# Graph attention with a residual normalization: the exponential, the shifts and the store of a block one quarter later

**Profiler page.** The page is one execution under the profiler, slowest core; times in us unless marked ns, Lnnn a source line. Parts: engine busy times, 40 slices in busy tenths (PEclk is TensorE's granted clock), DMA queues, the critical chain, the costliest instruction groups (busy, mean ns, idle before and its releaser), DMA issues.

```text
span 642.4 us, 21024 instructions
## 1 busy us (share of the span) xinstructions
PE 546.4 (85%) x8455; PEld 522.8 (81%) x8455; DVE 568.3 (88%) x916; ACT 545.0 (85%) x951; POOL 54.4 (8%) x38
## 2 busy tenths in 40 slices
PE   4995755989979978997899789979998989997991
PEld 2464655989979978997899789879998989997991
DVE  3567999898898999899989999899989998989983
ACT  1578398987899979999799979997999799989952
POOL 2017572000000000000000000000000000001000
PEclk9999697999979989998999899989999889998996
DMA  7765577897769877877977687678976989512000
GB/s 247 245 183 148 164 190 207 213 181 116 182 182 194 206 174 164 206 189 168 218 202 190 166 197 187 177 165 201 213 196 177 177 194 193 103 31 66 4 2 33
DMA packets 122391, 106.81 MB, mean 166 GB/s; under 512 B 72632, under 2 KB 85432, under 8 KB 122300
## 3 DMA queue, kind: packets, MB, share of 16 engines
q1 hardware_dynamic: 118080, 101.28, 67.3%
q10 hardware_dynamic: 4224, 4.19, 2.0%
HBM read 84.41 MB, written 4.26 MB: 138 GB/s over the span
## 4 chain that ended last, share of the span: by engine, by line
issue 84%; PE 5%; ACT 4%; DVE 3%; DMA 2%; POOL 1%; SPq 0%; POOLq 0%; ACTq 0%; DVEq 0%
ACT sgn L492 2%; PE acc L424 2%; DVE store_parts L826 1%; DMA bits<-in_x 1%; PE acc L387 1%; DMA mask<-adj_by 1%; ACT store_parts L562 1%; PE tb L402 1%; POOL store_parts L354 1%; PE acc L445 1%; PE acc L402 0%; POOL scratch L354 0%; DVE bits L677 0%; DVE mask L653 0%; ACT y L536 0%
## 5 line engine op out<-in xcount | busy, mean ns | idle before, releaser
L387 PE MATMUL acc<-store_parts,bits 128*128 128x130 f16 x8192 | 489.1, 224 | 72.1 <-DVE bits L677 51.2
L387 PEld LDWEIGHTS acc<-store_parts,bits 128*128 128x128 fp8e4 x8192 | 483.8, 100 | 78.0 <-issue 78.0
L506 ACT ACTIVATE sgn<-slb,slr 128x512 int8<-128x512 f32 x674 | 428.1, 721 | 4.7 <-ACT y L536 4.7
L677 DVE SCALAR_TENSOR_TENSOR bits<-sgn,mask 128x1024 uint32<-128x1024 uint32 x128 | 161.3, 1260 | 28.2 <-ACT sgn L506 21.5
L663 DVE TENSOR_SCALAR sgn<-slb,nsr 128x512 uint8<-128x512 f32 x286 | 123.4, 480 | 0.0
L683 DVE TENSOR_SCALAR bits<-bits 128x1024 uint32<-128x1024 uint32 x128 | 91.0, 711 | 0.3
L640 DVE TENSOR_SCALAR adj_by<-adj_in 128x2048 uint8<-128x2048 int32 x64 | 78.3, 1223 | 0.0
L521 ACT ACTIVATE scratch<-acc,cn 128x130 f32<-128x130 f32 x128 | 46.1, 363 | 9.7 <-PE acc L387 9.7
L345 POOL TENSOR_TENSOR rstd<-var,half 128x4 f32<-128x4 f32 x8 | 9.7, 1211 | 526.3 <-DVE var L740 526.3
L492 ACT ACTIVATE sgn<-slb,slr 128x512 int8<-128x512 f32 x64 | 40.4, 711 | 0.0
L530 ACT ACTIVATE y<-y 128x1024 f32<-128x1024 f32 (+2 forms) x9 | 8.7, 962 | 33.5 <-DVE y L713 33.5
(11 more groups left out here) (72 smaller groups left out, 185.3 us busy)
## 6 DMA issues: line engine op xcount, KB each, us to landing
adj_in<-in_adj SPq DMA_DIRECT2D x128, 512.0 KB, 4.9
slb<-sl_rows SPq DMA_DIRECT2D x32, 256.0 KB, 4.6
bits<-in_x SPq DMA_DIRECT2D x8, 512.0 KB, 8.9
xin<-in_x SPq DMA_DIRECT2D x8, 512.0 KB, 5.2
out<-y ACTq DMA_DIRECT2D x8, 512.0 KB, 4.1
mask<-adj_by SPq DMA_TRANSPOSE x128, 4.8
wts<-in_L_gnn_W SPq DMA_DIRECT2D x1, 256.0 KB, 2.8
y<-in_L_gnn_a_l SPq DMA_DIRECT2D x1, 128.0 KB, 4.0
```

The source lines that it names most:

```text
L387: last = nc.tensor.matmul(acc[:, bank, col:col + PW], by[i][:, q, b, s, :], parts[:, QB * k + q, b, h, i, :], start=first, stop=final, ski ...
L506: last = nc.scalar.activation(to[:, q, b, :], slb[:, h, :], ACT.Sign, bias=slr[:, QB * k + q, b, H + h:H + h + 1])
L677: nc.vector.scalar_tensor_tensor(out=pairs[k][1], in0=sgn[:, k, :], scalar=FLIP, in1=m, op0=ALU.bitwise_xor, op1=ALU.bitwise_and).then_inc ...
```

**Old kernel.**

- time, median of 3 runs: 644.4 us (643.84 to 644.95)
- the profiled execution's own time: 644.19 us
- its span, first to last instruction: 642.4 us
- mean granted TensorE clock: 0.946 of full speed
- TensorE busy: 546.4 us (85%)
- VectorE busy: 568.3 us (88%)
- ScalarE busy: 545.0 us (85%)
- GpSimd busy: 54.4 us (8%)
- exponential of the epilogue (L530, ScalarE): 9 times, 8.7 us busy
- normalization of the epilogue (L536, ScalarE): 32 times, 16.6 us busy

**Task.**

```python
mask = A + jnp.eye(n, dtype=A.dtype) > 0
Wh = (H @ W).reshape(n, N_HEADS, D_K)
sl = jnp.einsum('nhd,hd->nh', Wh, a_l)
sr = jnp.einsum('nhd,hd->nh', Wh, a_r)
e = jax.nn.leaky_relu(sl[:, :, None] + sr.T[None, :, :], negative_slope=NEG_SLOPE)
e = jnp.where(mask[:, None, :], e, -jnp.inf)
alpha = jnp.nan_to_num(jax.nn.softmax(e, axis=2), nan=0.0)
out = jnp.einsum('nhm,mhd->nhd', alpha, Wh).reshape(n, OUT_DIM)
...
x = _layernorm(x + jax.nn.elu(out), axis=-1)
```

**Modification.** Four constants grow by one: the exponential (ScalarE) and the finishing (VectorE: residual and moments) go from behind quarter 4 to behind quarter 5 of the next block, the shifts (VectorE) from 5 to 6, the normalization and the store (ScalarE) from 7 to 8. The division stays behind quarter 3. No instruction is added or removed.

```diff
-    AT_DIVIDE, AT_EXP, AT_FINISH, AT_SHIFTS, AT_NORM, AT_STORE = 3, 4, 4, 5, 7, 7
+    AT_DIVIDE, AT_EXP, AT_FINISH, AT_SHIFTS, AT_NORM, AT_STORE = 3, 5, 5, 6, 8, 8
```

**Forecast.** VectorE and ScalarE together were taken to bound the kernel; 1 to 2.1 us kept in each of seven blocks gives 7 to 15 us, taken as 9 us, so 635.5 us, range 628 to 643.5.

**Outcome.** Run time went down by 1.1%.

The changed kernel takes 637.85 us (median of 4 runs, 636.86 to 638.08) against 644.66 us of the kernel before beside it: ratio 0.9893, 95% interval 0.9876 to 0.991, so 6.8 us less.

A forecast was written before the change was run, and what follows sets the result against it.

The forecast's parts named there:

- The price per block: In each of seven blocks: VectorE's waits for ScalarE's signs count, 2.1 us at most; 1 to 2.1 us stays gained.
- The exponential's wait: ScalarE before the exponential: six compares ahead, 3.8 us, fill the 3.96 us wait for the division almost wholly.
- what is given back: ScalarE's new waits: 1.5 to 2.5 us at its normalization for the shift, perhaps 1 us for TensorE at the scaling.
- the shift's delay: VectorE's shift moves back with its finishing, from 319.43 by about one quarter to 324, so ScalarE arrives early at normalization.
- The other side: Later finishing makes ScalarE wait longer at the shift than at the division; 0.5 us a block make 648 us; slower 0.12.

**Why the prediction was right, and which term it mis-sized.**

**The cause.** VectorE and ScalarE each have about 63 us of work in a block of 67.6 us, and every engine works through its steps in order. Before the change ScalarE came to the exponential 3.96 us before VectorE had finished the division, stood still, and later delivered signs late: VectorE waited 2.1 to 2.2 us for them in each of six blocks and 2.5 us in the last. With the exponential one quarter later ScalarE does six compares first and waits 0.29 us. VectorE's waits for signs fell from 21.5 to 14.8 us over the span, 6.7 us, and the time by 6.8 us. With the exponential alone moved the kernel took 636.11 us against 644.38; with all moved but the exponential, 647.17 us. So the exponential's place is the cause.

**The price per block was right in kind.** The prediction said that not the 33.5 us of ScalarE's waits count, but VectorE's waits for signs, 2.1 us a block at most. With normalization and store one further quarter back, VectorE waits for no signs in a block in the middle of the kernel, and that block took 65.5 us instead of 67.6, the whole 2.1 us. That kernel took 630.05 us; its gain of 14.3 us over the seven blocks that carry an epilogue is 2.04 us a block, close to the bound.

**The exponential's wait was right.** Six compares of ScalarE were forecast to fill the 3.96 us almost wholly; 0.29 us was left.

**The mis-sized term is what is given back.** Forecast was that 1 to 2.1 us a block stay, of which 9 us in all was taken (1.3 a block); 1.0 a block stayed (2.13 to 1.13 us). The gain of 6.8 us lies just below the lower end of that sum, 7 us; the stated range, up to 643.5 us, was wider than the sum. The prediction named the shift's delay, but took two waits of ScalarE as deductions side by side: 1.5 to 2.5 us at the shift and perhaps 1 us at the scaling, where ScalarE takes a head's finished sums from TensorE. Taken from 3.8 us they leave 0.3 to 2.3 us, so the lower end of 1 us does not come out of its own terms. The runs show one deduction: the two waits share 2.5 to 2.6 us in each of five middle blocks, which leaves 1.1 of the 3.67 us that the exponential no longer waits. In one block of the changed kernel ScalarE stood 1.23 us at the scaling and 1.34 us at the shift, in another 2.52 us at the scaling and not at the shift: what it lost more at the one it stood less at the other. In both the normalization began 0.19 us behind VectorE's shift, and VectorE waited 1.1 us at the signs of quarter 10. A wait ahead of a point where the engine must wait anyway is free as long as it is no longer than the later wait that it takes the place of. With the exponential alone moved, ScalarE stood 3.51 us at the scaling in one block, the normalization began 1.49 us behind the shift, and that block took 67.5 us, as before the change. What binds otherwise is the stretch behind the shift: from the start of the normalization it takes 333.42 - 322.27 = 11.15 us until VectorE has those signs, and VectorE, from the same shift, was there 1.13 us earlier. With the normalization a quarter later that 1.1 us went, while 1.3 us at the scaling stayed.

**The part of the change that did not help.** Finishing, shift, normalization and store moved along, and alone they cost 2.8 us. The exponential alone gained 8.3 us, against 6.8 us of the whole change, each beside its own runs of before. The intervals of the two ratios overlap (0.9854 to 0.9887 and 0.9876 to 0.991), so the times alone do not separate the two; a block does: VectorE's residual wait was 0.70 us, against 1.13 us, and the block took 66.2 us, against 66.7. Moving the shift with VectorE's finishing moved the start of the chain that then bound.

**The other side did not come.** The prediction's way to 648 us was that ScalarE would wait longer at the shift than it had at the division. At the shift it waited 15.4 us in all, at the division it had waited 33.5. Without the last block's own epilogue, behind the last quarter, which the change leaves as it is, that is 10.6 us against 26.2.

**TensorE's waits were no price.** They fell by 5.5 us with the change, close to the gain, and could pass for the cause. With the exponential alone moved they stood at 52.6 us, 1.4 us over those of before, at a lower time. The Trainium skill, "Perfetto Trace Analysis", section "Identifying the Most-Contended Engine", takes, among engines such as VectorE and ScalarE, the one of highest occupancy as the one to work on first, and its section "Optimization Strategy" looks for the gaps on it and what they wait for. The trace agrees: VectorE's share is above ScalarE's, 88% to 85% before and 89% to 86% after, though in one block they are nearly level (63.4 and 63.0 us). VectorE's gaps for ScalarE's signs in one middle block were 2.13 us before, 1.13 us with the change, 0.70 us with the exponential alone, 2.38 us with all but the exponential and none with the normalization a quarter later still; the blocks took 67.6, 66.7, 66.2, 68.1 and 65.5 us. Over the span the sum of these gaps followed the time within about 1.5 us in the four kernels against the one before (-6.7 us for -6.8, -6.9 for -8.3, +2.3 for +2.8, and -13.1, from 21.5 to 8.4, for -14.3), and within 2.2 us the spans of the executions that were traced. The mean granted TensorE clock did not follow it: 0.946 before, 0.948 to 0.951 in the four, of which one was slower.

**What to carry to other kernels.**

When two engines with their steps in fixed order are both nearly full, price a move by the waits of the busier one for the other, in one block, not by the longest wait in the list: here 33.5 us of ScalarE's waits came to a gain of 6.8 us, and to 14.3 us with one further move. After taking one wait away, look for the next point where the same engine waits for the other, since the stretch behind that point sets what is left; waits ahead of it are free as long as they are no longer than the wait that they take the place of, 2.5 to 2.6 us here; one of 3.51 us was not free. Move a consumer without moving its producer where the order of the data allows it: the slack between them is what the move was to make.

**What the runs showed that had not been expected.**

VectorE's wait at quarter 10 was 1.09 and 1.13 us in two blocks where ScalarE's wait for TensorE on the way was 1.23 and 2.52 us: the difference was taken up whole by the wait at the shift. And taking a piece of VectorE's work out of a quarter made it wait: with the finishing moved and the exponential not, VectorE came to quarter 5 early and stood 1.30 us for ScalarE's signs, a place where the kernel before has no such wait.
